# Channel cross-attention on one core: the last batches' products reordered behind the last gram, the last half stored in two quarters, 36 warm-up products for 42

**Profiler page.** The page is one execution under the profiler, slowest core; times in us unless marked ns, Lnnn a source line. Parts: engine busy times, 40 slices in busy tenths (PEclk is TensorE's granted clock), DMA queues, the critical chain, the costliest instruction groups (busy, mean ns, idle before and its releaser), DMA issues.

```text
span 128.8 us, 2675 instructions
## 1 busy us (share of the span) xinstructions
PE 121.5 (94%) x858; PEld 109.8 (85%) x858; DVE 71.2 (55%) x210; ACT 86.3 (67%) x194; POOL 77.3 (60%) x41
## 2 busy tenths in 40 slices
PE   6979999999999999999999999999999999979890
PEld 6859998899999999898989898989989898956560
DVE  0045364537878535969633978762787873433410
ACT  3133967875959595768687686779495959595131
POOL 5000779685586877295958386857649595958000
PEclk9999999999999999999999999999999999999998
DMA  3999999999999999999999999999999240400344
GB/s 102 358 416 408 410 312 258 248 248 270 296 211 275 252 384 353 327 242 350 310 270 397 332 325 245 325 304 283 416 416 380 85 163 0 163 0 23 148 165 163
DMA packets 16349, 34.25 MB, mean 266 GB/s; under 512 B 1360, under 2 KB 9680, under 8 KB 16336
## 3 DMA queue, kind: packets, MB, share of 16 engines
q1 hardware_dynamic: 11696, 29.36, 70.9%
q10 hardware_dynamic: 4640, 4.72, 14.2%
HBM read 25.69 MB, written 8.39 MB: 265 GB/s over the span
## 4 chain that ended last, share of the span: by engine, by line
PE 83%; DMA 5%; ACT 4%; issue 2%; DVE 2%; SPq 1%; ACTq 1%
PE out_ps L303 32%; PE gram_bank L283 21%; PE sy_bank L323 6%; DMA g_raw<-in_ctx_dram 5%; PE gt_ps L262 5%; PE xt_ps L262 4%; PE t_bank L359 3%; PE sy_bank L373 3%; PE t_bank L360 3%; PE sy_bank L372 3%; ACT expd L420 2%; PE uv_bank L314 1%; PE uv_bank L316 1%; PE uv_bank L315 1%; DVE probs L512 1%
## 5 line engine op out<-in xcount | busy, mean ns | idle before, releaser
L200 POOL TENSOR_TENSOR x_lo<-x_raw,x_hi 128x1024 fp32r<-128x1024 f32 x16 | 38.0, 2377 | 38.5 <-ACT x_hi L389 38.5
L203 POOL TENSOR_TENSOR g_lo<-g_raw,g_hi 128x1024 fp32r<-128x1024 f32 x16 | 38.0, 2376 | 2.0 <-ACT g_hi L389 2.0
L283 PE MATMUL gram_bank<-gt,xt 128*128 128x128 f32 x256 | 33.8, 275 | 0.0
L283 PEld LDWEIGHTS gram_bank<-gt,xt 128*128 128x128 f32 x256 | 31.2, 192 | 0.0
L396 ACT COPY out_sb<-out_ps 128x512 f32<-128x512 f32 x32 | 18.6, 581 | 4.5 <-PE out_ps L303 3.1
L478 DVE COPY gt<-gt_ps 128x512 f32<-128x512 f32 x16 | 11.0, 688 | 19.1 <-PE gt_ps L262 19.1
L420 ACT ACTIVATE expd<-scores,min_neg 128x128 f32<-128x128 f32 x32 | 12.6, 395 | 8.6 <-DVE min_neg L491 8.6
L389 ACT CAST g_hi<-g_raw 128x1024 fp32r<-128x1024 f32 x16 | 16.9, 1055 | 0.0
L389 ACT CAST x_hi<-x_raw 128x1024 fp32r<-128x1024 f32 x16 | 16.6, 1035 | 0.0
L402 ACT COPY xt<-xt_ps 128x512 f32<-128x512 f32 x16 | 9.4, 587 | 9.2 <-PE xt_ps L262 9.2
L454 ACT CAST t_hi<-t_bank 128x256 fp32r<-128x256 f32 x16 | 6.0, 372 | 14.1 <-DVE t_bank L529 14.1
(11 more groups left out here) (49 smaller groups left out, 206.4 us busy)
## 6 DMA issues: line engine op xcount, KB each, us to landing
x_raw<-in_x_dram SPq DMA_DIRECT2D x15, 512.0 KB, 15.1
g_raw<-in_ctx_dram SPq DMA_DIRECT2D x15, 512.0 KB, 14.6
out_dram<-out_sb SPq DMA_DIRECT2D x15, 512.0 KB, 14.5
xz<-in_x_dram SPq DMA_DIRECT2D x8, 256.0 KB, 12.1
gz<-in_ctx_dram SPq DMA_DIRECT2D x8, 256.0 KB, 14.6
xz<-in_x_dram ACTq DMA_DIRECT2D x8, 256.0 KB, 10.8
gz<-in_ctx_dram ACTq DMA_DIRECT2D x8, 256.0 KB, 13.4
x_raw<-in_x_dram SPq DMA_DIRECT2D x2, 256.0 KB, 4.4
```

The costliest lines, as they stand in the source:

```text
L200: nc.gpsimd.tensor_tensor(x_lo[:, slot, :], x_raw[:, raw_slot, :], x_hi[:, slot, :].bitcast(F32), ALU.subtract).then_inc(x_lo_ready, 1)
L203: nc.gpsimd.tensor_tensor(g_lo[:, slot, :], g_raw[:, raw_slot, :], g_hi[:, slot, :].bitcast(F32), ALU.subtract).then_inc(g_lo_ready, 1)
L283: last = nc.tensor.matmul(gram_ps, xt[:, b % 2, cols], gt[:, b % 2, cols], start=(t == 0), stop=(t == TILES - 1))
```

**Timings so far.**

| what | value |
|---|---|
| time, median of 3 | 130.85 us (130.83 to 130.98) |
| the profiled execution's own time | 130.88 us |
| its span in the profile | 128.8 us, granted TensorE clock 0.996 |
| TensorE busy | 121.5 us (94%) |
| ScalarE, GpSimd, VectorE busy | 86.3, 77.3, 71.2 us (67%, 60%, 55%) |
| TensorE busy from 12 to 102 us | 89.72 of 90.00 us |
| TensorE busy from 114 to 126.5 us | 3.48 of 4.00, 1.21 of 2.00, 3.77 of 4.00, 1.71 of 2.50 us |
| chain that ended last | PE 83%, DMA 5%, ACT 4%, issue 2%, DVE 2% |

**Computes.**

```python
# B, C, N, H = 16, 128, 1024, 8;  d = C // H = 16;  rgb = x^T, geo = ctx^T, each (B, N, C)
def heads(x, w):
    return (x @ w.T).reshape(b, n, H, d).transpose(0, 2, 1, 3)

def xca(q, k, v):                         # attention between channels, over the N positions
    attn = softmax(einsum('bhni,bhnj->bhij', q, k) * scale, axis=-1)
    out = einsum('bhnd,bhde->bhne', v, attn)
    return out.transpose(0, 2, 1, 3).reshape(b, n, c)

res_p2r = xca(heads(rgb, wq_rgb),   heads(geo, wk_point), heads(geo, wv_point)) @ proj_p2r.T
res_r2p = xca(heads(geo, wq_point), heads(rgb, wk_rgb),   heads(rgb, wv_rgb))   @ proj_r2p.T
return transpose(rgb + res_p2r) + transpose(geo + res_r2p)
```

**Modification.** The loop of steps now ends with step 16 (the last gram) on TensorE, ScalarE and VectorE, and what follows is written out, engine by engine. In step 16 the second half of the last product of batch 12 is left out and comes behind the gram of batch 15. The scores of batch 15 go to the bank `xt_ps`. The second half of batch 15 is done as two quarters of 256 columns, the last of them in `gt_ps`, each copied and stored by itself. `WARM` is 36. The helpers called (`s_product`, `t_product`, `gram_high`, `exponents`, `copy_uv`, `t_high`, `mask_scores`, `gram_low`, `normalise`, `copy_y`, `sum_t`, `t_low`) hold the same instructions and waits as the loop's body did.

```diff
-WARM = 42
+WARM = 36
+        last_s_ps = xt_ps[:, 0:2 * P]
+        third, fourth = slice(HALF, HALF + HALF // 2), slice(HALF + HALF // 2, N)
 # SyncE, end
-            for half in range(2):
-                sp.wait_ge(half_copied, 2 * B - 1 + half)
-                cols = slice(half * HALF, (half + 1) * HALF)
-                sp.dma_start(out[B - 1][:, cols], out_sb[:, (B - 1) % OUT_SLOTS, cols]).then_inc(last_stored[half], 16)
+            sp.wait_ge(half_copied, 2 * B - 1)
+            sp.dma_start(out[B - 1][:, first], out_sb[:, last_slot, first]).then_inc(last_stored[0], 16)
+            sp.wait_ge(quarter_copied, 1)
+            sp.dma_start(out[B - 1][:, third], out_sb[:, last_slot, third]).then_inc(last_stored[1], 16)
+            sp.wait_ge(quarter_copied, 2)
+            sp.dma_start(out[B - 1][:, fourth], out_sb[:, last_slot, fourth]).then_inc(last_stored[2], 16)
 # TensorE
+            def last_quarter(cols, ps):
+                b = B - 1
+                ...
+                for n, (w, which, moving) in enumerate(parts):
+                    last = nc.tensor.matmul(ps, w[:, b % 2, which, :], moving[:, slot, cols], start=(n == 0),
+                                            stop=(n == len(parts) - 1))
+                last.then_inc(quarter_done, 1)
-            for i in range(B + 4):
+            for i in range(B + 1):
                 g, s, y, l = i - 1, i - 2, i - 3, i - 4
                 if l >= 0:
-                    if l != B - 2:
-                        last_parts(l, 0)
-                    if l < B - 3 or l == B - 1:
-                        last_parts(l, 1)
-                if 0 <= s < B and l >= 0:
+                    last_product(l, 0)
+                    if l != B - 4:
+                        last_product(l, 1)
                     uv_product(s)
 ...
-                if i == B + 1:
-
-                    last_parts(B - 3, 1)
-                    last_parts(B - 2, 0)
+            last_product(B - 4, 1)
+            uv_product(B - 1)
+            last_product(B - 3, 0, 0, 3)
+            y_product(B - 2)
+            pe.wait_ge(xt_copied, 2 * len(on_tensor))
+            s_product(B - 1, last_s_ps)
+            last_product(B - 3, 0, 3, 6)
+            t_product(B - 2)
+            last_product(B - 3, 1)
+            y_product(B - 1)
+            last_product(B - 2, 0, 0, 3)
+            t_product(B - 1)
+            last_product(B - 2, 0, 3, 6)
+            last_product(B - 2, 1)
+            last_product(B - 1, 0)
+            pe.wait_ge(half_copied, 2 * B - 2)
+            last_quarter(third, out_ps[:, third])
+            pe.wait_ge(gt_ready, 2 * on_tensor[-1] + 2)
+            last_quarter(fourth, gt_ps[:, 0:HALF // 2])
 # ScalarE, behind its loop (now range(B + 1), without the second half of batch 12)
+            gram_high(B - 1)
+            exponents(B - 2)
+            copy_uv(B - 1)
+            evacuate(B - 4, 1)
+            split_hi(B - 1, x_raw, x_loaded, x_hi, x_hi_ready)
+            evacuate(B - 3, 0)
+            exponents(B - 1)
+            t_high(B - 2)
+            split_hi(B - 1, g_raw, g_loaded, g_hi, g_hi_ready)
+            evacuate(B - 3, 1)
+            evacuate(B - 2, 0)
+            t_high(B - 1)
+            evacuate(B - 2, 1)
+            evacuate(B - 1, 0)
+            for quarter, (cols, ps) in enumerate(((third, out_ps[:, third]), (fourth, gt_ps[:, 0:HALF // 2]))):
+                act.wait_ge(quarter_done, quarter + 1)
+                nc.scalar.copy(out_sb[:, (B - 1) % OUT_SLOTS, cols], ps).then_inc(quarter_copied, 1)
 # VectorE, behind its loop (now range(B + 1))
+            gram_low(B - 1)
+            mask_scores(B - 2, s_ps)
+            normalise(B - 2)
+            copy_y(B - 2)
+            mask_scores(B - 1, last_s_ps)
+            sum_t(B - 2)
+            normalise(B - 1)
+            t_low(B - 2)
+            copy_y(B - 1)
+            sum_t(B - 1)
+            t_low(B - 1)
```

More of the change, by code:

```diff
@@ L109, in bass_cross_channel_attention @@
         out_stored = [sem(f"out_stored{s}") for s in range(OUT_SLOTS)]
-        last_stored = [sem(f"last_stored{half}") for half in range(2)]
+        last_stored = [sem(f"last_stored{part}") for part in range(3)]
         w_loaded = sem("w_loaded")
@@ L144, in bass_cross_channel_attention @@
         half_copied = sem("half_copied")
+        quarter_done = sem("quarter_done")
+        quarter_copied = sem("quarter_copied")
         x_turn = x.rearrange("b (a k) (q m) -> q k (b a) m", a=QUADS, q=QUADS)
@@ L243, in _ @@
                     store(i - 5)
-            for half in range(2):
-                sp.wait_ge(half_copied, 2 * B - 1 + half)
-                cols = slice(half * HALF, (half + 1) * HALF)
-                sp.dma_start(out[B - 1][:, cols], out_sb[:, (B - 1) % OUT_SLOTS, cols]).then_inc(last_stored[half], 16)
+            last_slot = (B - 1) % OUT_SLOTS
+            sp.wait_ge(half_copied, 2 * B - 1)
[4 more added lines that the diff above has]
+            sp.dma_start(out[B - 1][:, fourth], out_sb[:, last_slot, fourth]).then_inc(last_stored[2], 16)
             for s in range(OUT_SLOTS):
                 sp.wait_ge(out_stored[s], 16 * len(range(s, B - 1, OUT_SLOTS)))
-            for half in range(2):
-                sp.wait_ge(last_stored[half], 16)
+            for part in range(3):
+                sp.wait_ge(last_stored[part], 16)
         @block.tensor
@@ L286, in gram_half, with last_product @@
                     last.then_inc(gram_done, 1)
-            def last_parts(b, half, first=0, end=6):
+            def last_product(b, half, start=0, end=6):
                 slot = b % SPLIT_SLOTS
@@ L291, in last_parts @@
                 parts = [(t_hi, 0, x_hi), (t_hi, 1, g_hi), (t_hi, 0, x_lo), (t_hi, 1, g_lo), (t_lo, 0, x_hi), (t_lo, 1, g_hi)]
-                if half == 0:
+                if half == 0 and start == 0:
                     pe.wait_ge(t_hi_ready, b + 1)
-                if first == 0 and b >= 1:
+                if start == 0 and b >= 1:
                     pe.wait_ge(half_copied, 2 * (b - 1) + 1 + half)
-                for n in range(first, end):
+                for n in range(start, end):
                     w, which, moving = parts[n]
@@ L306, in last_parts @@
                     last.then_inc(half_done, 1)
+            def last_quarter(cols, ps):
+                b = B - 1
+                slot = b % SPLIT_SLOTS
+                parts = [(t_hi, 0, x_hi), (t_hi, 1, g_hi), (t_hi, 0, x_lo), (t_hi, 1, g_lo), (t_lo, 0, x_hi), (t_lo, 1, g_hi)]
+                for n, (w, which, moving) in enumerate(parts):
+                    last = nc.tensor.matmul(ps, w[:, b % 2, which, :], moving[:, slot, cols], start=(n == 0),
+                                            stop=(n == len(parts) - 1))
+                last.then_inc(quarter_done, 1)
             def uv_product(s):
@@ L330, in _, with t_product, s_product @@
             pe.wait_ge(ident_ready, 2)
-            for i in range(B + 4):
+            def t_product(y):
+                pe.wait_ge(y_copied, y + 1)
+                if y >= 1:
+                    pe.wait_ge(t_lo_ready, y)
+                nc.tensor.matmul(t_ps[:, 0:P], y_sb[:, 1, :], w_sb[:, PR, :], start=True, stop=True)
+                nc.tensor.matmul(t_ps[:, P:2 * P], y_sb[:, 0, :], w_sb[:, PP, :], start=True,
+                                 stop=True).then_inc(t_done, 1)
+            def s_product(s, ps):
+                pe.wait_ge(uv_copied, s + 1)
+                if s == 0:
+                    pe.wait_ge(w_loaded, 16)
+                else:
+                    pe.wait_ge(s_masked, 2 * s)
+                nc.tensor.matmul(ps[:, 0:P], uv[:, 0, :], w_sb[:, WKP, :], start=True, stop=True)
+                nc.tensor.matmul(ps[:, P:2 * P], w_sb[:, WQP, :], uv[:, 1, :], start=True,
+                                 stop=True).then_inc(s_done, 1)
+            for i in range(B + 1):
                 g, s, y, l = i - 1, i - 2, i - 3, i - 4
                 if l >= 0:
-                    if l != B - 2:
-                        last_parts(l, 0)
-                    if l < B - 3 or l == B - 1:
-                        last_parts(l, 1)
-                if 0 <= s < B and l >= 0:
+                    last_product(l, 0)
+                    if l != B - 4:
+                        last_product(l, 1)
                     uv_product(s)
@@ L342, in _ @@
                     turn_half(i, 0)
-                if 0 <= s < B and l < 0:
+                if s >= 0 and l < 0:
                     uv_product(s)
-                if 0 <= y < B and i not in on_tensor:
+                if y >= 0 and i not in on_tensor:
                     y_product(y)
-                if i == B + 2:
-                    last_parts(B - 2, 1, 0, 3)
-                if 0 <= g < B:
+                if g >= 0:
                     gram_half(g, 0)
-                if 0 <= y < B and i in on_tensor:
+                if y >= 0 and i in on_tensor:
                     y_product(y)
@@ L354, in _ @@
```

(107 more changed lines are left out.)

**Forecast.** The prediction took TensorE to bound the kernel: 1.6 us off its end, 0.2 us off the last copy and 0.3 us off the last store sum to 2.1 us, so 130.85 - 2.1 = 128.7 us, range 127.8 to 129.7.

**After the run.** Faster: a run takes 1.3% less time than it did.

The changed kernel takes 129.20 us (129.13 to 129.27) where the kernel before took 130.91 us (130.83 to 130.98) beside it: a ratio of 0.987, with a 95% interval of 0.9856 to 0.9885, or 1.7 us less. The profiled execution took 129.13 us, with a span of 127.1 us (before: 130.88 and 128.8).

A forecast was written before the change was run, and what follows sets the result against it.

The forecast's parts named there:

- TensorE bounds the end, and its waits there are what the change removes: End of TensorE's stream: products held back fill most of some 2.5 us of gaps; net 1.6 us off TensorE's end.
- A new wait before y of batch 13: TensorE, end: uv of batch 14 moves 1.4 us ahead, y still needs probabilities ending at 107.39; about 0.5 us idle.
- A wait of about 0.5 us before y of batch 15, by ScalarE's order: TensorE, end: following ScalarE in its new order, the softmax of batch 15 comes about 0.5 us late for its y.
- The copy of 256 columns: Last copy, behind TensorE's end: 0.37 us, as uv's, for 0.59 us, so 0.2 us less.
- 0.3 us off the last store, which now has 128 KB: Last store, 128 KB for 256 KB: 0.3 us off the 2.5 us between the last copy's end and the span's.
- Nothing from fewer warm-up products: Start: six fewer let first transposes begin earlier, but TensorE later waits 0.6 us for batch 1's ctx; no gain.
- The way to slower, a held-back product that delays ScalarE and GpSimd in turn by 2.5 us: End: batch 15's x split waits for batch 12's second half; time about 131.3 us; slower given 0.04.

**Why the prediction was right in direction and range, and 0.4 us too large.**

The main cause of the measured 1.7 us (130.91 to 129.20 us) is that TensorE, which sets the end, finishes the same products 1.4 us earlier: products held back stand where it used to wait for the short steps of the last two batches. Counted between issues, its gaps there were 0.52, 0.76, 0.96 and 0.39 us, 2.63 us in all; now there are two, of 0.53 us ahead of the last gram and 0.85 us behind it, 1.38 us in all. The last copy of 256 columns for 512 gives 0.2 us more. The rest is 0.2 us at the start less 0.1 us at the store.

- **TensorE bounds the end, and its waits there are what the change removes: right, 0.2 us too large.** Forecast were 1.6 us, though the forecast's own parts, gaps of 2.5 us less two new waits of 0.5 us, give 1.5 us at most; the last copy began 1.41 us earlier, counted from the load at the start that TensorE waits for. With the second half of batch 12 put back ahead of the last gram, the kernel took 129.69 us, 0.5 us more, with waits of 0.6, 0.35 and 0.2 us at the steps of batches 14 and 15. So this half is worth 0.5 us of the 1.4 us; the rest, from the order of what follows, is read from the gaps and was not taken apart by runs.
- **A new wait before y of batch 13: right, in place and size.** About 0.5 us was forecast, since uv moves 1.4 us ahead and the probabilities don't; the gap between the issues was 0.53 us (uv ends its issue at 106.84 us, y starts at 107.37 us).
- **A wait of about 0.5 us before y of batch 15, by ScalarE's order: there, but larger and for a second reason.** From the last issue ahead of y (116.21 + 0.23 = 116.44 us) to y (117.29 us) it is 0.85 us. ScalarE copies a half of batch 13 ahead of the exponents of batch 15, which therefore begin at 115.28 us with their masked scores there at 114.6 us; and the probabilities then took 0.74 us for 0.42 us, because GpSimd was working on the x low part. The forecast costed this operation at its usual time. With the exponents put first and GpSimd unchanged, the probabilities started earlier, took 1.37 us, and ended again 0.3 us behind GpSimd, and the time stayed at 129.22 us; with GpSimd's x low part cut in two and its second half behind the probabilities as well, they took 0.43 us, the wait went, and four of six executions took 128.35 to 128.71 us. With the cut alone they took 0.43 us too, and the time was 129.07 us. So the probabilities are held while GpSimd's subtraction runs, and mending one of the two delays without the other gives little or nothing.
  The Trainium skill, page "SBUF — State Buffer", section "SBUF: two separate sides", says that VectorE and GpSimd share a pair of ports by an exclusive lock, which a VectorE operation with two SBUF inputs meets against a GpSimd one that reads SBUF, and that the one that comes second is blocked fully until the first is done. The traces agree: 0.42 us alone, 0.74 and 1.37 us beside GpSimd, each time with its end 0.28 to 0.29 us behind GpSimd's.
- **The copy of 256 columns: right.** 0.37 us for 0.59 us, 0.2 us forecast. With the last half in one piece the kernel took 129.41 us, 0.2 us more.
- **0.3 us off the last store, which now has 128 KB: this term failed.** No row stood behind the 0.3 us. From the end of the last copy to the end of the execution it was 4.61 us, for 4.55 us before (about 2 us of either lie outside the span). The store landed in 2.0 to 2.1 us, like the 256 KB of before. With the two stores ahead of it left out it landed in 1.8 us, in one execution that ended 4.47 us behind its last copy: so their company costs something, but without it the gain would still be 0.1 us and not 0.3 us. What the smaller size saves by itself stays open, since no run stores 256 KB alone. This term is off by 0.4 us and TensorE's by 0.2 us; the 0.2 us at the start, which was not forecast, makes up for a part, and 2.1 us became 1.7 us.
  The Trainium skill, page "DMA: Bandwidth & Descriptors", section "Anatomy of one DMA — SWDGE (gpsimd) path", gives a fixed 2.0 us and bytes over 436 GB/s for a transfer issued by GpSimd; by it, halving 256 KB would save an estimated 0.3 us. These stores are issued by SyncE; the traces show 2.0 to 2.1 us for either size behind other stores, and no run shows the saving.
- **Nothing from fewer warm-up products: not settled.** With 36 products alone the kernel before took 130.85 us for 130.94 us beside it (ratio 0.9991, interval 0.9963 to 1.0018), and TensorE still waited for the ctx of batch 1. The changed kernel started 0.18 us earlier at that load in its trace, but over ten traces with 36 products that start fell anywhere from 9.03 to 9.52 us. The changed kernel with 42 products took 129.44 us, 0.2 us more, all of it ahead of that load in its trace; that is of the size of this scatter, and whether a part belongs to the warm-up stays open.
- **The way to slower, a held-back product that delays ScalarE and GpSimd in turn by 2.5 us: it did not come so.** GpSimd's low part of x of batch 15 began at 114.47 us, for 114.10 us before, only 0.4 us later. ScalarE's order did delay the exponents, and GpSimd the probabilities, but the gap that they leave ahead of y of batch 15 is 0.85 us, where the gaps of before came to 2.63 us.

A version that fills both new waits (half of the held-back products of batch 12 left in step 16, the exponents of batch 15 first, GpSimd's low part in two halves around the probabilities) took 128.11 us (ratio to before 0.9779, interval 0.9736 to 0.9822). No wait of TensorE is listed at the end, and its last copy ended 1.18 us earlier than in the changed kernel: those two waits, 1.38 us between issues, were most of what the change left over.

**What to carry to other kernels.**

When a drain is reordered so that the busiest engine has work for every wait, walk each step's chain again with the new times, since work moved behind a point also moves the steps ahead of it onto inputs that did not move. Look at what other engines do in the new place of a short step: an operation that always ran in a gap of GpSimd's may land in the middle of one. Cutting the last transfer in two paid here by the shorter copy ahead of it, 0.2 us; at the store it gave nothing, so count there from the measured landing of transfers in company, not from the bytes.

**What the runs showed of the hardware.**

- VectorE's product of two SBUF tensors (128x256, 0.42 us) waits for the end of a running GpSimd subtraction of two SBUF tensors: 1.37 us when it started 1.08 us ahead of that end, 0.74 us when it started 0.46 us ahead. In all batches of the kernel before it fell into GpSimd's pauses and took 0.42 to 0.43 us, so nothing of this stood in that profile.
- VectorE's reciprocal of 128x2, with one SBUF tensor, ran at 0.17 us in the middle of the same GpSimd operation (116.19 us, GpSimd from 114.47 to 116.86 us), as long as in GpSimd's pauses.
- The landing of a store of 128 KB was 1.8 us alone (one execution), 2.0 to 2.1 us behind two others, 2.4 to 2.6 us for the middle one of the three.
- The ctx of batch 1 released TensorE anywhere from 9.03 to 9.52 us in ten traces of kernels with 36 warm-up products, which limits what a change of the warm-up can be seen to do.
